# Ten loads moved from a layer norm's block to the experts' block, and the soft experts' sums spread over four column groups

### Which function is being tuned?

```python
logits = (h @ router_w.T + router_b).reshape(T, O, E)
probs = jax.nn.softmax(logits.astype(jnp.float32), axis=-1)
w, sel = jax.lax.top_k(probs, TOP_K)
w = w / jnp.sum(w, axis=-1, keepdims=True)
t_idx = jnp.arange(T)[:, None, None]
c = jnp.zeros((T, E), dtype=h.dtype).at[t_idx, sel].add(w)
expert_out = jnp.einsum('th,eoh->teo', h, expert_w) + expert_b[None, :, :]
final = jnp.einsum('te,teo->to', c, expert_out)
```

### What does the change do?

The function that issues the 18 loads is cut in two. The first eight (ctx to linear) stay in the block of "ln1"; the other ten (wqkv to be1) are issued by SyncE in the experts' block. In the soft experts, the sums of a batch, 16 products into 8 rows of PSUM, become 16 products into 32 rows each: experts 2s and 2s+1 go to column group s, rows 32s and 32s+1, with one of two picking matrices of 32 columns; the four groups follow one another in the innermost loop. The shares, transposed, thus lie on rows 0, 1, 32, 33, 64, ..., with zeros between; the transposes, the copies and the bias product take all 128 rows, the bias is padded to match, and the last copy picks the eight columns.

```diff
-def moe_experts_0(nc, k):
+def moe_experts_0(nc, k, loads):
...
+        @block.sync
+        def _(sp):
+            loads(sp)
...
-        weight, pick = sb("weight", [P, 2, OT, E1, T]), sb("pick", [P, E1, E1])
+        weight, pick = sb("weight", [P, 2, OT, E1, T]), sb("pick", [P, 2, SPAN])
+        SETS = E1 // 2
...
-                for e in range(E1):
+                for half in range(2):
                     for o in range(OT):
-                        last = nc.tensor.matmul(k.ps[0:E1, 4, 0:T], pick[:, e, :], weight[:, b % 2, o, e, :],
-                                                start=e == 0 and o == 0, stop=e == E1 - 1 and o == OT - 1)
+                        for s in range(SETS):
+                            last = nc.tensor.matmul(k.ps[SPAN * s:SPAN * (s + 1), 4, 0:T], pick[:, half, :], weight[:, b % 2, o, 2 * s + half, :],
+                                                    start=half == 0 and o == 0, stop=half == 1 and o == OT - 1)
...
-                    last = nc.tensor.transpose(k.ps[:, 5, t * E1:(t + 1) * E1], k.shareT[:, b * T + t * P:b * T + (t + 1) * P], k.ident[0:E1, 0:E1])
+                    last = nc.tensor.transpose(k.ps[:, 5, t * P:(t + 1) * P], k.shareT[:, b * T + t * P:b * T + (t + 1) * P], k.ident[:])
...
-                nc.vector.tensor_copy(k.shareT[:, b * T:(b + 1) * T], k.ps[0:E1, 4, 0:T]).then_inc(shareT_ready, 1)
+                nc.vector.tensor_copy(k.shareT[:, b * T:(b + 1) * T], k.ps[:, 4, 0:T]).then_inc(shareT_ready, 1)
...
-                nc.vector.tensor_copy(k.share[:, 2 * b:2 * b + 2, :], k.ps[:, 5, 0:2 * E1].rearrange("p (t e) -> p t e", t=2)).then_inc(share_ready, 1)
+                nc.vector.tensor_copy(k.share[:, 2 * b:2 * b + 2, :].rearrange("p t (s h) -> p t s h", h=2),
+                                      k.ps[:, 5, 0:2 * P].rearrange("p (t s m) -> p t s m", t=2, m=SPAN)[:, :, :, 0:2]).then_inc(share_ready, 1)
...
-            def later_weights(sp):
+            def expert_weights(sp):
...
                 load(sp, k.linear[:], d["linear"].rearrange("k p e h -> p k e h"), k.linear_loaded)
+            def later_weights(sp):
+
                 load(sp, k.wqkv[:], d["wqkv"].rearrange("k p e -> p k e"), k.wqkv_loaded)
...
-            layernorm(nc, k, "ln1", False, later_weights)
+            layernorm(nc, k, "ln1", False, expert_weights)
...
-            moe_experts_0(nc, k)
+            moe_experts_0(nc, k, later_weights)
```

More of the change, by code:

```diff
@@ L795 @@
 E1 = 8
+SPAN = 32
 def soft_experts_1(nc, k):
@@ L950, in _ @@
             dve.wait_ge(pick_ready, 1)
-            nc.vector.memset(pick[:].rearrange("p e m -> p (e m)")[:, 0:E1 * E1:E1 + 1], 1.0).then_inc(pick_ready, 1)
+            nc.vector.memset(pick[:].rearrange("p h m -> p (h m)")[:, 0:SPAN + 2:SPAN + 1], 1.0).then_inc(pick_ready, 1)
             def both(level, out, a, b_, op):
@@ L2174, in build @@
         k.rw1, k.rb1 = sb("rw1", [P, KT, E1, C]), sb("rb1", [P, 2, E1])
-        k.we1, k.be1 = sb("we1", [P, KT, E1, C]), sb("be1", [E1, C])
+        k.we1, k.be1 = sb("we1", [P, KT, E1, C]), sb("be1", [P, C])
         with ExitStack() as layer:
@@ L2217, in build @@
         sb = lambda n, s: whole.enter_context(nc.sbuf_tensor(n, s, F32))
-        k.share, k.shareT = sb("share", [P, TILES, E1]), sb("shareT", [E1, TOK])
+        k.share, k.shareT = sb("share", [P, TILES, E1]), sb("shareT", [P, TOK])
         layernorm(nc, k, "ln5")
@@ L2271 @@
         "we1": a["L1_ffn_expert_w"].transpose(2, 0, 1).reshape(KT, P, E1, C),
-        "be1": a["L1_ffn_expert_b"],
+        "be1": np.concatenate([a["L1_ffn_expert_b"].reshape(E1 // 2, 2, C), np.zeros((E1 // 2, SPAN - 2, C), np.float32)], 1).reshape(P, C),
     }
```

### What does the profiler show before the change?

The page is one execution under the profiler, slowest core; times in us unless marked ns, Lnnn a source line. Parts: engine busy times, 40 slices in busy tenths (PEclk is TensorE's granted clock), DMA queues, the critical chain, the costliest instruction groups (busy, mean ns, idle before and its releaser), DMA issues. The chain is left out here.

```text
span 1824.2 us, 26903 instructions
## 1 busy us (share of the span) xinstructions
PE 1555.6 (85%) x10344; PEld 1139.2 (62%) x10344; DVE 1106.1 (61%) x1950; ACT 669.1 (37%) x1252; POOL 445.9 (24%) x724
## 2 busy tenths in 40 slices
PE   4895899999999999999999999548999476666887
PEld 3453677777777777777777788435555365354543
DVE  2696465766677657666776565432333643867884
ACT  1352454445444543454445444012111221525440
POOL 0082450812605408127045000000000111002220
PEclk9898889888988998899889988878999766787999
DMA  1443314023113131141131210160000000000000
GB/s 34 131 139 114 78 56 105 7 81 87 56 34 78 56 98 14 63 104 48 42 79 56 63 23 7 59 248 0 0 1 0 12 8 1 1 1 1 0 1 23
DMA packets 107338, 91.65 MB, mean 50 GB/s; under 512 B 86024, under 2 KB 92560, under 8 KB 104144
## 3 DMA queue, kind: packets, MB, share of 16 engines
q1 hardware_dynamic: 107216, 89.99, 16.6%
HBM read 69.50 MB, written 20.47 MB: 49 GB/s over the span
## 5 line engine op out<-in xcount | busy, mean ns | idle before, releaser
L1593 PE MATMUL ps<-xT,wf 128*128 128x512 f32 x640 | 303.9, 607 | 30.0 <-DVE hd_qT L1142 14.0
L1593 PEld LDWEIGHTS ps<-xT,wf 128*128 128x128 f32 x640 | 114.9, 194 | 146.7 <-issue 102.7
L1956 DVE SCALAR_TENSOR_TENSOR hd_bp<-ps,w,hd_E 128x512 f32<-128x512 f32 (+1 forms) x256 | 137.4, 610 | 50.6 <-issue 26.0
L1523 POOL TENSOR_SCALAR_AFFINE_SELECT hd_cbc<-hd_cbc 128x256 f32<-128x256 f32 x64 | 26.0, 406 | 519.3 <-DMA hd_kT<-kT_d 479.2
L1142 DVE SCALAR_TENSOR_TENSOR hd_vT<-ps,wf,hd_vT 128x510 f32<-128x510 f32 (+2 forms) x192 | 140.1, 743 | 8.3 <-ACT hd_vT L1843 3.8
L1240 POOL TENSOR_TENSOR h_inv_inv<-h_inv_inv,h_inv_prod 128x31 f32<-128x31 f32 (+15 forms) x217 | 121.3, 559 | 17.0
L1674 PE MATMUL ps<-hd_wo,hd_gT 128*128 128x256 f32 x512 | 123.0, 384 | 2.3 <-DVE x L2027 2.3
L272 PE MATMUL ps<-xT,gate 128*128 128x512 f32 x256 | 114.0, 599 | 6.2 <-PEq L161 6.2
L2020 DVE SCALAR_TENSOR_TENSOR hd_gT<-ps,hd_nwh,hd_sz 128x512 f32<-128x512 f32 x64 | 48.0, 750 | 112.6 <-PE ps L1664 112.6
L1237 POOL TENSOR_TENSOR h_inv_prod<-h_inv_low,h_inv_inv 128x31 f32<-128x31 f32 (+15 forms) x217 | 109.8, 506 | 17.5
L1674 PEld LDWEIGHTS ps<-hd_wo,hd_gT 128*128 128x128 f32 x512 | 95.6, 192 | 27.2 <-issue 13.4
(11 more groups left out here) (287 smaller groups left out, 3439.5 us busy)
## 6 DMA issues: line engine op xcount, KB each, us to landing
hd_cbc<-crow_d SPq DMA_DIRECT2D x16, 1024.0 KB, 6.0
wf<-in_wf SPq DMA_DIRECT2D x16, 646.0 KB, 4.0
kT_d<-ks_kc SPq DMA_DIRECT2D x16, 512.0 KB, 3.1
hd_kT<-kT_d SPq DMA_DIRECT2D x16, 512.0 KB, 7.9
hd_Z<-invT_d SPq DMA_DIRECT2D x64, 64.0 KB, 4.5
hd_wo<-in_wo SPq DMA_DIRECT2D x16, 256.0 KB, 4.0
gate<-in_gate SPq DMA_DIRECT2D x1, 4096.0 KB, 15.3
h_inv_gram<-gram_d SPq DMA_DIRECT2D x28, 128.0 KB, 7.1
```

The lines of the kernel that those rows point to most:

```text
L1593: last = nc.tensor.matmul(k.ps[:, g, :], wf[e][:, at:at + P], k.xT[:, c, g * BANK:(g + 1) * BANK], start=c == 0, stop=c == KT - 1)
L1956: last = nc.vector.scalar_tensor_tensor(out=out[:, b, v], in0=k.ps[:, bank + c, 0:2 * n].rearrange("p (n t) -> p n t", n=2), scalar=col(k. ...
```

### How long did it take before?

| | before |
|---|---|
| median of 3 runs | 1825.93 us (1824.42 to 1828.4) |
| the profiled execution's own time | 1825.95 us |
| its span | 1824.2 us, 26,903 instructions |
| TensorE busy | 1555.6 us, 85% of the span |
| VectorE busy | 1106.1 us, 61% |
| ScalarE busy | 669.1 us, 37% |
| mean granted clock of TensorE | 0.876 of full speed |

### Did it help?

Run time went down by 1.4%.

The changed kernel took 1799.50 us, the median of 4 runs (1799.07 to 1801.72), and the kernel before 1825.92 us beside it (1824.42 to 1828.4): a ratio of 0.986, 95% interval 0.9838 to 0.9882, 26.4 us less. The profiled execution took 1799.07 us with a span of 1797.4 us. Instructions are as many as before; TensorE is busy 20 us less.

What follows compares the result with a forecast made beforehand. SyncE's load issues were taken to hold the layer norm's block, and TensorE's sums the last and partly the middle batches of the soft experts: 1825.9 - 15.8 - 5.5 - 5.5 = 1799 us, between 1791 and 1807.

Steps and rivals of the forecast that it cites:

- The loads: Layer norm ahead of the cross-attention: with eight issues left there, the attention's first product begins near 1184.4, saving 15.8 us.
- The price of a batch of sums: Soft experts' sums on TensorE: 2.8 us a batch instead of 8.3, 5.5 less, so 22 us of TensorE time go.
- The share of the middle batches: Soft experts, two middle batches: VectorE busy 66.77 of 78 us, at most 11.2 us can come out; half taken, 5.5.
- The last batch: Soft experts, last batch: TensorE alone sets the pace, 16.39 of 17 us busy, so 5.5 us come out whole.
- The first batch: Soft experts, first batch: nothing gained, as VectorE holds it.
- The rival with the clock: Soft experts: TensorE falls to its lower clock, the middle stretch's 66 us nearly double, some 1850 us; slower given 0.01.
- The sum: Whole kernel: 1825.9 less 15.8 for the loads and 5.5 twice for the soft experts' sums, 1799 us.

### Why was the prediction right, and where its sizes were off?

The main cause of the result is that SyncE's loads no longer hold the end of a block: with the loads moved alone, the way from the end of the heads (the last addition to x of the first attention) to the first score of the soft experts fell from 452.57 to 435.53 us, 17 of the 25.4 us that the two profiled executions differ by behind that mark. The other 8.3 us come from the sums: spread alone, they took the soft experts from 197.33 to 188.99 us. The prediction put the time at 1799 us, and 1799.5 was measured; its terms were 15.8 for the loads and 11 for the sums, and it gave 0.97 to a faster kernel, which the interval of the ratio, 0.9838 to 0.9882, bears out.

**The loads: right.** It said that the attention waits for the last of 18 issues, so that with eight the layer norm's tokens would release it, 15.8 us sooner. Counted from the end of the heads, the attention's first product came 15.97 us sooner (25.89 to 9.92 us). Another 1.1 us came behind it, not foreseen: 0.54 of them in that first product, 9.43 us instead of 9.97, at a granted clock of 0.75 instead of 0.71. (TensorE's idle time ahead of it fell from 26.62 to 10.65 us, but that alone does not set it: with the sums spread alone it took 9.61 us behind 27.34 us of idle time.) That it is the issue and not the traffic was shown by issuing the ten loads inside the attention: SyncE was held up until 1200.53 us there, yet the attention ended as early, 29.32 us after the heads' end in both kernels, and its products took 9.41 us against 9.43. The wait had been long because the issues themselves were: behind `gate` and `linear`, `rw` took 5.80 us to issue, and 0.43 us in the experts' block. Its row before and after:

```profile
1191.77 5.80 SPq L2127 DMA_DIRECT2D rw<-in_rw  x1
```

```profile
1228.13 0.43 SPq L2135 DMA_DIRECT2D rw<-in_rw  x1
```

**The price of a batch of sums: right.** It was read off the cross-attention's products of the same shape, 2.8 us a batch; 12.1 us for four is 3.0. The cause is the overlap of column groups: 32-column tiles in one group alone took 33.2 us, as before (33.3), groups one after the other 22.2, interleaved 12.1. The Trainium skill's page "TensorEngine Tiling (Array Packing)", section "Theoretical Speedup", gives up to 4x where a dimension is at most 32. The trace comes near: 7.07 us to 1.93 in batch 2, at a clock of 1.00, 3.7x, though over all four batches only 2.8x.

**The share of the middle batches: the mechanism right, the size off, 4.0 us instead of 5.5.** The prediction took half of VectorE's 11.2 us of idle time. From the sums of batch 1 to those of batch 3 the kernel went from 71.50 to 67.54 us. What caps it is VectorE's chain: with three quarters of the sums left out, the stretch stayed at 67.51 us, and the chain of work that ended last, followed back through this stretch, is mostly VectorE's. And VectorE itself got longer in it, 62.3 us busy instead of 60.5 for the same instructions. One maximum, `sr_high`, which lies on that chain, carries most of that, 2.80 us instead of 1.22. The timelines of before and after, with the subtraction on GpSimd ahead of it:

```profile
1732.11 4.52 POOL L944 TENSOR_TENSOR sr_shifted<-sr_logits,sr_lse 128x2048 f32<-128x2048 f32 x1 [15.38 <-DVE sr_lse L981]
...
1738.04 1.22 DVE L954 TENSOR_TENSOR sr_high<-sr_logits 128x1024 f32<-128x1024 f32 x1
```

```profile
1712.17 4.51 POOL L951 TENSOR_TENSOR sr_shifted<-sr_logits,sr_lse 128x2048 f32<-128x2048 f32 x1 [13.88 <-DVE sr_lse L988]
...
1714.97 2.80 DVE L961 TENSOR_TENSOR sr_high<-sr_logits 128x1024 f32<-128x1024 f32 x1
```

Before, VectorE waited for TensorE past the end of GpSimd's instruction (1736.63) and then took 1.22 us. Now it starts the maximum 2.80 us into that instruction, and ends it 1.09 us after GpSimd's end at 1716.68 (1717.77): about its undisturbed length, counted from there. So 1.6 us of what TensorE gave were lost to GpSimd. The meeting itself is not new: of the eight such maxima in the soft experts six already took 2.85 to 3.19 us before, behind the same subtraction, and the change brings in the one that had escaped. The Trainium skill's page "SBUF — State Buffer", section "Who interferes with whom", says that a VectorE instruction with two SBUF inputs contends with a GpSimd one that reads SBUF, and calls the lock on the ports that they share exclusive. The trace agrees, with these times. That is read from the traces; no run moved the GpSimd instruction away.

**The last batch: the mechanism right, 4.4 us instead of 5.5.** From its sums to the end of the span it went from 38.97 to 34.58 us. The sums fell from 8.76 to 3.64 us, not to 2.8, and the products behind them rose from 7.13 to 7.77 us. TensorE's timeline there, before and after:

```profile
1784.61 0.69 PE L880 MATMUL ps<-be,shareT 8*128 8x256 f32 x2 [3.11 <-DVE x L1016]
1785.23 8.76 PE L859 MATMUL ps<-sr_weight,sr_pick 128*8 128x256 f32 x32
1793.92 7.13 PE L877 MATMUL ps<-we,xT 128*128 128x512 f32 x16
```

```profile
1761.67 1.22 PE L887 MATMUL ps<-be,shareT 128*128 128x256 f32 x2 [3.10 <-DVE x L1024]
1762.82 3.64 PE L866 MATMUL ps<-sr_weight,sr_pick 128*32 128x256 f32 x32
1766.39 7.77 PE L884 MATMUL ps<-we,xT 128*128 128x512 f32 x16
```

The busy times by stretch of the changed kernel show why, batch 2's sums and then those of batch 3 with the two products ahead of them (PE, PEld, DVE, ACT, POOL, granted clock):

```profile
1732.10:1734.00 1.90, 1.90 (x34) 0.97 (x33) 1.53 (x3) 1.88 (x5) 1.90 (x1) 1.00 0.04 9
1761.70:1766.40 4.70, 4.70 (x35) 1.87 (x35) 1.39 (x3) 0.00 (x0) 0.00 (x0) 0.50 0.00 0
```

At a clock of 1.00 the 32 records took 1.93 us, at 0.50, its lower level of 1.2 GHz, 3.64; TensorE had waited 3.10 us for VectorE ahead of them. That wait alone is not the reason, for before the change it was 3.11 us: there the two products with `be` behind it still ran at 1.00, and the sums of batch 3 at 0.81 on average. With a quarter of the sums the products behind them took 9.07 us: what TensorE saves here it pays back in part, as the products now run through a part of the time at the lower clock that the sums had filled.

**The first batch: right, nothing.** From the first score to the sums of batch 1 it took 86.86 us before and 86.88 after.

**The rival with the clock: present, but small.** The prediction named a fall to the lower clock in the soft experts as the way to 1850 us (by its own row, 66 us at a clock of 0.96, it would rather be some 1860: an estimate, 61 us more at 0.50). The middle stretch went from 0.96 to 0.92, and there the time hung on VectorE; only the last batch paid, as above.

**The sum.** 17.06 and 8.33 make 25.4 us, where 26.8 was forecast and 26.4 measured. The forecast came closer in total than in its parts: the loads gave 1.3 us more, the sums 2.7 us less, and that these errors have opposite signs is luck. The last 1 us is not assigned; the end of the heads alone varies by 2.9 us between executions.

### What carries over to other kernels?

Look at the engine that issues DMAs when a block ends late: the row before the first instruction of the next block may be an issue, and an issue behind large loads can last microseconds (up to 5.80 here), so those that nobody awaits belong in a block with long work of its own. A product with few output columns can be spread over column groups, and gains most where the groups alternate from one instruction to the next (1.93 us here, 4.59 with the groups in turn); its price is in the trace if any stage already runs that shape. Before counting TensorE time as gained, look at what the other engines do in the freed interval: here VectorE moved forward into a GpSimd instruction and lost 1.6 us to it.

### What did the runs show of the hardware that was not expected?

- SyncE's issue of the same load `rw` took 5.80 us while the DMA engines were working off `gate` and `linear`, and 0.43 us in the experts' block.
- Column groups overlap in part even when each gets all its products before the next: 4.59 us for 32 records, against 7.09 in one group and 1.93 interleaved, all at a granted clock of 1.00.
- A VectorE maximum of 1.22 us took 2.80 us when it started during a GpSimd subtraction; in the kernel before, six of its eight kind took 2.85 to 3.19 us in the same way.
- The windowed attention, unchanged code, took 132.0 us in some executions and 135.7 in others; 16 of its products took 2.00 us at a granted clock of 1.00 in one, and 3.58 us at 0.55 in the other.
